# The order of ScalarE's copies and scalings within a chunk of a graph network kernel

**Profile.** The page is one execution under the profiler, slowest core; times in us unless marked ns, Lnnn a source line. Parts: engine busy times, 40 slices in busy tenths (PEclk is TensorE's granted clock), DMA queues, the critical chain, the costliest instruction groups (busy, mean ns, idle before and its releaser), DMA issues.

```text
span 10334.2 us, 189824 instructions
## 1 busy us (share of the span) xinstructions
PE 6599.5 (64%) x43147; PEld 4852.3 (47%) x43147; DVE 4985.9 (48%) x15028; ACT 3720.2 (36%) x11389; POOL 3075.5 (30%) x3147
## 2 busy tenths in 40 slices
PE   3566666665656555565555555556555336999999
PEld 1233333333333333343334443434444136999999
DVE  5876665565555555554455444444444313222222
ACT  3123344444444444454445544545445010000000
POOL 2122333343333344444344444444443000000000
PEclk6988887787777777777777777777777557999999
DMA  2011111111111111111111111111112445999999
GB/s 68 9 34 48 37 51 51 64 52 51 52 51 54 62 53 63 55 66 54 65 54 66 54 66 66 54 65 58 62 65 61 17 13 195 381 381 372 385 385 354
DMA packets 381748, 1082.29 MB, mean 105 GB/s; under 512 B 255047, under 2 KB 255047, under 8 KB 305224
## 3 DMA queue, kind: packets, MB, share of 16 engines
q1 hardware_dynamic: 266168, 968.39, 26.0%
q0 software_dynamic: 100352, 102.96, 4.6%
q10 hardware_dynamic: 14902, 8.11, 0.4%
HBM read 751.65 MB, written 327.56 MB: 104 GB/s over the span
## 4 chain that ended last, share of the span: by engine, by line
PE 35%; issue 19%; DVEq 17%; DVE 13%; another core or an unknown queue 8%; ACT 6%; DMA 2%; SPq 0%; ACTq 0%
PE pw L768 15%; PE pw L653 10%; PE pw L688 7%; DVE rE L970 6%; DVEq L966 5%; ACT rE L498 4%; DVE rE L966 3%; DVEq L986 3%; DVEq L1026 2%; DVEq L970 2%; DVEq L1034 2%; DVE rE L1005 1%; ACT rB L529 1%; PE pw L739 1%
## 5 line engine op out<-in xcount | busy, mean ns | idle before, releaser
L454 POOL DMA_INDIRECT rE<-in_x,idx x3136 | 3071.4, 979 | 4869.9 <-DMA idx<-idx_d 2079.2
L653 PE MATMUL pw<-rE 128*128 (+1 forms) x10780 | 2797.9, 394 | 1432.4 <-DVE rE L970 713.1
L529 ACT CAST rB<-pw 128x800 bf16<-128x800 f32 x1568 | 1287.3, 822 | 4275.5 <-remote 1780.6
L970 DVE TENSOR_SCALAR rE<-iperm,gcol,wbase 128x784 f16 x5300 | 2586.5, 488 | 227.3 <-issue 216.0
L966 DVE TENSOR_SCALAR rE<-iota_h,locol 128x128 f16 (+1 forms) x5390 | 1393.3, 258 | 1999.0 <-issue 1095.6
L498 ACT ACTIVATE rE<-rE,cols 128x64 f32<-128x64 f32 x9408 | 2330.0, 337 | 9.3 <-DMA tab<-tab_d 7.9
L688 PE MATMUL pw<-rE 128*128 128x193 f32 x7824 | 1809.0, 396 | 797.9 <-DVE rA L963 454.2
L653 PEld LDWEIGHTS pw<-rE 128*128 (+1 forms) x10780 | 1095.8, 105 | 2526.8 <-issue 2085.2
L688 PEld LDWEIGHTS pw<-rE 128*128 128x128 f32 x7824 | 1659.3, 237 | 894.1 <-DVE rE L1005 511.4
L645 PE MATMUL pw<-zero 128*128 128x1 bf16 x3144 | 321.0, 171 | 1096.6 <-ACT rB L529 795.5
L645 PEld LDWEIGHTS pw<-zero 128*128 128x128 bf16 x3144 | 278.7, 107 | 1510.4 <-ACT rB L529 970.0
(11 more groups left out here) (177 smaller groups left out, 1706.7 us busy)
## 6 DMA issues: line engine op xcount, KB each, us to landing
rA<-count SPq DMA_DIRECT2D x392, 1568.0 KB, 8.4
count<-rB SPq DMA_DIRECT2D x196, 1568.0 KB, 7.5
rE<-in_x,idx POOLq DMA_INDIRECT x3136
cols<-cols_d SPq DMA_DIRECT2D x98, 64.0 KB
cols_d<-rA SPq DMA_DIRECT2D x3, 1568.0 KB, 5.2
rA<-in_edge_attr ACTq DMA_DIRECT2D x1, 4608.0 KB
out<-gcol ACTq DMA_DIRECT2D x97, 32.0 KB, 6.1
rE<-in_x SPq DMA_DIRECT2D x24, 128.0 KB, 2.2
```

The lines of the kernel that those rows point to most:

```text
L454: pool.indirect_dma_start(out=gath[:, s, u * CB + b, :], out_offset=None, in_=x, in_offset=bass.IndirectOffsetOnAxis(ap=idx[:, s, u * CB + ...
L529: act.copy(stage[:, s, :, j * W:(j + 1) * W].rearrange("p (b h) n -> p b h n", b=2), pw[j % 2][:, :, 0:CW].rearrange("p b (h n) -> p b h n ...
L653: t = pe.matmul(pb[bank + h][:, 0:CW], left(r, b), right(r, b, h), start=False, stop=False, skip_group_check=True)
L970: return V.tensor_scalar(out.rearrange("p (h c) -> p h c", h=2)[:, :, 0:HB * W], iperm[:].rearrange("p (h c) -> p h c", h=2), gcol[:, bass ...
```

**Old kernel.**

| what | value |
|---|---|
| median of 3 runs | 10309.4 us |
| the profiled execution | 10336.0 us, span 10334.2 us, clock 0.797 |
| PE busy | 6599.5 us (64%) |
| DVE busy | 4985.9 us (48%) |
| ACT busy | 3720.2 us (36%) |
| L498, scalings on ACT | x9408, 2330.0 us busy |
| L529, copies on ACT | x1568, 1287.3 us busy, 4275.5 us idle before |
| L653, window matmuls on PE | x10780, 2797.9 us busy |
| L688, combinations on PE | x7824, 1809.0 us busy |

**Reference program.**

```python
gauss = jnp.exp(jnp.sum(-0.5 * diff * diff / (EPS + sigma[None] ** 2), axis=-1))
xj = x[src] @ g
msg = jnp.einsum('eko,ek->eo', xj.reshape(E, K, OUT_DIM), gauss)
summed = jax.ops.segment_sum(msg, dst, num_segments=N_NODES)
cnt = jax.ops.segment_sum(jnp.ones((E,), x.dtype), dst, num_segments=N_NODES)
aggr = summed / jnp.maximum(cnt, 1.0)[:, None]
return aggr + x @ root_w + bias
...
nbr_sum = jax.ops.segment_sum(msg, edge_dst, num_segments=n_nodes)
deg = jax.ops.segment_sum(jnp.ones((edge_dst.shape[0],), h.dtype), edge_dst, num_segments=n_nodes)
nbr_mean = nbr_sum / jnp.maximum(deg, 1.0)[:, None]
return h @ W_self + nbr_mean @ W_neigh + b
```

**Change tried.** Before, ScalarE scaled six of the eight batches of the next chunk ahead of the chunk's first copy and the last two ahead of the second copy. After, it copies the first window, then takes turns: two batches ahead of the second, third and fourth copy each, and the last two batches after the fourth.

```diff
-                    if ahead:
-                        for v in range(2):
-                            rows(s2, u2, v)
-                    if ahead:
-                        rows(s2, u2, 2)
                     for jj in range(4):
                         j = 4 * u + jj
-                        if ahead and jj == 1:
-                            rows(s2, u2, 3)
+                        if ahead and jj:
+                            rows(s2, u2, jj - 1)
                         act.wait_ge(a_win, 2 * JW * i + (s * JW + j + 1))
                         act.copy(stage[:, s, :, j * W:(j + 1) * W].rearrange("p (b h) n -> p b h n", b=2),
                                  pw[j % 2][:, :, 0:CW].rearrange("p b (h n) -> p b h n", n=W)).then_inc(a_evac, 1)
+                    if ahead:
+                        rows(s2, u2, 3)
```

**Outcome.** The kernel now needs 6.6% more time.

The changed kernel is slower: 11003.01 us, the median of 8 runs (10975.76 to 11023.95), against 10313.37 us for the kernel before in the same comparison (8 runs, 10294.37 to 10331.32). The ratio is 1.0664, with a 95% interval of 1.0649 to 1.0679, or 690 us more. The profiled execution has a span of 11026.1 us at a mean granted clock of 0.766, against 10334.2 us at 0.797.

What follows compares the result with a forecast made beforehand. The prediction took TensorE to be held by ScalarE's copies and, after the change, by late scalings before each combination. About 200 us won against 425 us lost gave 10309 + 225, about 10535 us; range 10230 to 10900 us, 8 times in 10.

Steps and rivals of the forecast that it cites:

- The direction and the mechanism: At each chunk's end: TensorE's combination begins later, behind the last copy and scalings; slower, at a chance of 0.66.
- Its length: Delay of a combination: 0.82 us of copy plus 1.55 us of scaling come first, priced at 2.5 us a chunk.
- ScalarE mostly has time: Between copies: ScalarE waits for a window's close in 602 cases, so it was taken to have time mostly.
- Its count: Chunks whose combination is delayed: about 170 of 392, at 2.5 us each, 425 us lost.
- The cover: Before combinations: where VectorE's one-hots come late anyway, the delay is hidden; TensorE waited 392.8 us in 158 waits for VectorE's sum.
- The gain: TensorE's waits for copies, 780.5 us in 269 waits: the first copy goes out at its window's close, about 200 us won.

**Why the prediction was right in direction and wrong in size.**

**The main cause.** TensorE's combination of a chunk needs all eight scaled batches, and after the change the last of them are scaled behind the chunk's last copy. Over the whole span TensorE waited 1379.3 us for scalings in 341 waits where it had waited 12.5 us in 5. In 375 of the 391 chunks behind the first the combination began under 0.75 us after the last scaling had ended; before the change it began at least 2.6 us after it in every chunk. Moving only the last two batches' scalings behind the last copy, with the rest left as it was, makes the kernel slower by the ratio 1.0548 (1.0531 to 1.0566), most of the change's 1.0664 (1.0649 to 1.0679). Taking each scaling one place earlier, with the turns kept and none behind the last copy, leaves 1.0241 (1.0223 to 1.0260).

**The direction and the mechanism** were forecast: a combination that begins later, because the copy and the scaling now come first. They held.

**Its length was undersized.** The forecast took one copy and one turn of scalings (six, for two batches), 2.5 us, from one chunk of the trace before. Measured are 4.0 us a wait. In the new order a turn of ScalarE, a copy and six scalings, takes 2.15 us (copies start at 4017.67 and 4019.81 us), and TensorE's short windows take less (openings at 4011.71 and 4013.11 us), so TensorE runs ahead until it has used both sets of PSUM banks. The forecast held that ScalarE mostly has time. But when TensorE closed the fourth window, ScalarE still owed more than one turn's six scalings in 319 of the 391 chunks, and the last scaling ended 3.35 us after that close on average. With the last scalings moved alone, where ScalarE is not behind, the wait is 3.2 us.

**Its count was undersized, and this is the larger miss.** The step that failed is the forecast's term of 170 of 392 chunks at 2.5 us, 425 us lost, which held the late combination hidden in the other 222, as TensorE would have waited for VectorE's one-hots there anyway. Held beside the same chunk of the kernel before, the combination begins over 0.5 us later behind the close of the fourth window in 348 of 391 chunks, by 1104 us together or 3.2 us each. Over all chunks the time from that close to the combination grew by 1019 us.

The cover itself was no error: in the 72 chunks in which the combination had already begun 2.5 us or more behind the close, this time did not grow (39 us less in all). There were only 72 of them. In 250 chunks the combination had begun within 1 us of the close, and these alone lost 931 us. The 1379 us of waits for scalings are therefore not all new: the wait for VectorE's sum fell from 454.2 to 218.2 us and that on nothing visible from 243.1 to 100.1, so TensorE's idle time before its combinations rose by 937.5 us, from 797.9 to 1735.4.

**The gain was put in the wrong place.** The forecast had 200 us fewer waits for copies, since the first copy no longer stands behind 18 scalings. Those waits went from 795.5 to 829.8 us. At the third window's opening, which needs the first copy, they fell from 630 to 532 us; at the fourth's, which needs the second copy, they rose from 158 to 300. With the first copy moved ahead alone and nothing behind the last, TensorE waited 1629.7 us for copies and the kernel took the ratio 1.0423 (1.0406 to 1.0441). The Trainium skill, PSUM — Partial Sum Buffer, section Summary: rules for kernel authors, says to evacuate promptly, as its space is tight; these runs show that a prompt first copy is no gain by itself, when the work that it displaces falls before the next copies or the next combination.

**A gain that was not priced came instead.** The four windows of a chunk take 1.74 us less after the change (11.44 against 13.18 us, from all records of the two traces), 680 us in all. The 1019 us between the fourth window's close and the combination, and 356 us from the combination's start to the next window's opening, less these 680, make up the loss of about 690 us. VectorE's lead may explain part: with TensorE held up it had its pairs ready, and TensorE's idle time for them fell from 713.1 to 497.2 us, until VectorE was four pairs ahead and stood itself (its wait for window matmuls rose from 208.7 to 1040.8 us). TensorE's idle time before window matmuls on nothing visible fell too, from 710.0 to 487.8 us; what may lie behind that is told under the hardware below. Neither was isolated by a run.

**The clock was left out of the sum, and it matters little.** The combinations grew by 431 us of busy time, from 396 to 466 ns a matmul, and in the chunk looked at the combination ran at a granted clock of 0.50, the 1.2 GHz level, after 5.00 us of idle time. That looks like a second main cause. But with nine extra matmuls of zeros in the wait, which gave back 270 us of combination time, the kernel ran in 10957.9 us against 11015.9 us for the changed kernel beside it: 58 us. With eighteen the combination matmuls came to 358 ns, under the 396 of the kernel before, and the ratio of the times was 1.0614, beside 1.0664 without them. What the combinations gave back, the windows took again: with nine, 0.58 of 0.69 us a chunk, while TensorE's wait for copies rose from 797.4 to 973.6 us.

With 690 us measured against 225 us forecast, the time lay above the range's upper end of 10900 us. What stays open is how the rest of the loss, beyond what the moved last scalings cost alone (1.0548 of 1.0664), divides between the longer wait and the shorter windows. The three other orders that were tried, at 1.0548, 1.0423 and 1.0241, do not add up to the change: each puts the same scalings in TensorE's way at another place.

**What to carry to other kernels.**

Work that an engine does ahead is cheapest where the engine that needs it is busy with something else: here ScalarE's scalings filled TensorE's combination, and the same scalings, in about the same busy time, cost 6.6% once they stood between the last window and the next combination. When a change puts work before a hand-over, count it in every round, and add up all that the late engine still owes at that point, as deep as the buffers let the other run ahead. A wait of the old trace hides a new one only in the rounds in which it is as long: count those rounds (here 72 of 391) before pricing the others, as a total of waits does not show them.

**What the runs showed of the hardware.**

In some of the stretches in which GpSimd issues its gathers (L454), instructions on registers are slow on VectorE's and TensorE's queues. Pieces of the chain of waits after, in a stretch in which GpSimd was issuing (start, us, what; DVEq is VectorE's queue):

```profile
4033.30 0.71 DVEq L967
...
4034.73 0.70 DVEq L963
...
4036.13 0.70 DVEq L967
```

Nine in ten of the other register instructions of these two lines take 0.09 to 0.19 us in this kernel. Counted from the records between 600 us and the last scaling, as register, branch and semaphore instructions of 0.60 to 0.76 us, there are 2423 in the kernel before and 1016 after; taken together where their starts lie under 3 us apart, they form 282 stretches of 1983 us in all before, and 193 of 869 us after. 99% or more of these start within 3 us of a gather's issue, where such times are 59% of the loop before and 55% after. Issuing alone does not bring it about: some 24,000 such instructions of the kernel after began as near to a gather's issue and took under 0.3 us.

A chunk's gathers start when its buffers' last scaling is done, so the change moved some of them from the windows, where VectorE and TensorE loop on registers for every pair, to the wait and the combination: 2117 of the 3136 were issued in the windows before, 1504 after. That goes with the shorter windows, but no run moved the gathers alone, so it is not shown that they are the reason.
